# Batch 0's expert probabilities spread through DRAM instead of by picking products, in a fused cross-attention and mixture-of-experts kernel

**Profile.** One profiled execution on the slowest core, in us unless ns is written; L12 is line 12 of the kernel. 1 busy time (PEld: TensorE's weight loads), 2 busy tenths in 40 slices (PEclk: granted clock), 3 DMA queues, 4 the chain that ended last, 5 costly groups with the idle time before them and its releaser, 6 DMA issues.

```text
span 93.2 us, 1532 instructions
## 1 busy us (share of the span) xinstructions
PE 88.8 (95%) x446; PEld 72.6 (78%) x446; DVE 64.3 (69%) x184; ACT 63.0 (68%) x132; POOL 67.5 (72%) x79
## 2 busy tenths in 40 slices
PE   5999999999999999999999999999999999999960
PEld 4698898978878778768887888888888888888940
DVE  2368798889579997547998373966758898665041
ACT  2565577699358699999696662767996959862210
POOL 6868555999967899999975564098698498996000
PEclk9999999999999999999999999999999999999997
DMA  2969970000002850000000005980000020000002
GB/s 66 303 212 372 425 319 11 0 0 0 0 0 83 284 207 0 0 0 0 11 0 0 0 11 183 396 322 0 7 0 0 0 113 0 4 0 0 0 30 83
DMA packets 2776, 8.01 MB, mean 86 GB/s; under 512 B 320, under 2 KB 960, under 8 KB 2768
## 3 DMA queue, kind: packets, MB, share of 16 engines
q1 hardware_dynamic: 2480, 7.70, 22.7%
q10 hardware_dynamic: 288, 0.22, 0.8%
HBM read 7.36 MB, written 0.56 MB: 85 GB/s over the span
## 4 chain that ended last, share of the span: by engine, by line
PE 85%; ACT 8%; issue 2%; DVE 2%; ACTq 0%; DVEq 0%
PE H1a L784 11%; PE H1b L784 11%; PE H2b L784 11%; PE H2a L784 11%; PE Yb L819 4%; PE Yb L823 3%; PE Yb L821 3%; PE Ya L741 3%; PE Ya L821 3%; PE Ya L823 3%; PE Ya L819 3%; ACT w_hi L354 2%; ACT hid_hi L440 2%; ACT x_n L463 1%; PE Yb L758 1%
## 5 line engine op out<-in xcount | busy, mean ns | idle before, releaser
L301 POOL TENSOR_TENSOR hid_lo<-hid,hid_hi 128x512 fp32r<-128x512 f32 x31 | 39.6, 1301 | 10.2 <-ACT hid_hi L440 10.2
L440 ACT ACTIVATE hid_hi<-hid 128x512 fp32r<-128x512 f32 x32 | 19.4, 623 | 2.2 <-DVE hid L610 2.2
L295 POOL TENSOR_TENSOR w_lo<-w_raw,w_hi 128x384 fp32r<-128x384 f32 x16 | 16.2, 1014 | 3.5 <-DVE x_n L549 1.8
L600 DVE TENSOR_TENSOR glu<-silu,H2a 128x512 f32<-128x512 f32 x16 | 11.0, 687 | 9.1 <-ACT silu L434 5.7
L434 ACT ACTIVATE silu<-H1b 128x512 f32<-128x512 f32 x15 | 8.9, 595 | 8.0 <-PE H1b L784 7.7
L600 DVE TENSOR_TENSOR glu<-silu,H2b 128x512 f32<-128x512 f32 x15 | 10.3, 687 | 5.6 <-ACT silu L434 3.8
L434 ACT ACTIVATE silu<-H1a 128x512 f32<-128x512 f32 x16 | 9.4, 590 | 2.9 <-PE H1a L784 2.8
L610 DVE TENSOR_TENSOR hid<-glu,PBa 128x512 f32<-128x512 f32 x16 | 10.9, 681 | 0.1
L610 DVE TENSOR_TENSOR hid<-glu,PBb 128x512 f32<-128x512 f32 x16 | 10.6, 682 | 0.1
L784 PE MATMUL H1a<-x_hi,w_hi 128*128 128x512 f32 (+1 forms) x17 | 6.9, 406 | 0.2 <-ACT x_hi L371 0.2
L784 PE MATMUL H2a<-x_hi,w_hi 128*128 128x512 f32 (+1 forms) x17 | 6.5, 382 | 0.0
(11 more groups left out here) (238 smaller groups left out, 214.5 us busy)
## 6 DMA issues: line engine op xcount, KB each, us to landing
spread_b<-scratch SPq DMA_DIRECT2D x5, 512.0 KB, 4.6
w_raw<-weights SPq DMA_DIRECT2D x3, 768.0 KB, 6.1
w_raw<-weights SPq DMA_DIRECT2D x2, 384.0 KB, 3.7
spread_b<-scratch SPq DMA_DIRECT2D x1, 768.0 KB, 5.7
x_in<-x SPq DMA_DIRECT2D x2, 256.0 KB, 3.3
out<-x_n SPq DMA_DIRECT2D x1, 256.0 KB, 2.0
out<-x_n SPq DMA_DIRECT2D x2, 128.0 KB, 1.7
par_a<-params_a ACTq DMA_DIRECT2D x1, 142.0 KB, 3.2
```

The lines of the kernel that those rows point to most:

```text
L295: pool.tensor_tensor(out=w_lo[:, h], in0=w_raw[:, h], in1=w_hi[:, h], op=ALU.subtract).then_inc(s_wlo, 1)
L301: pool.tensor_tensor(out=hid_lo[:, s % RING], in0=hid[:, s % SHORT], in1=hid_hi[:, s % RING], op=ALU.subtract).then_inc(s_hlo, 1)
L440: act.activation(hid_hi[:, s % RING], hid[:, s % SHORT], ACT.Copy).then_inc(s_hhi, 1)
L600: dve.tensor_tensor(glu[:, s % RING], silu[:, s % SHORT], H2[bank_of(s)][:], ALU.mult).then_inc(s_glu, 1)
```

**Timings so far.**

- median of 3 runs: 94.62 us (94.34 to 94.92)
- profiled execution: 94.97 us, of which the profile's span is 93.2 us
- busy TensorE: 88.8 us (95% of the span)
- busy VectorE: 64.3 us (69%)
- busy ScalarE: 63.0 us (68%)
- busy GpSimd: 67.5 us (72%)
- all of TensorE's waits that the view of waits lists: 1.0, 0.5 and 0.2 us
- the chain that ended last: 85% TensorE, 8% ScalarE

**Computes.**

```python
x = x + tanh(g_xattn[0]) * xattn(layernorm(x), ctx_1024, Wq, bq, Wk, bk, Wv, bv)   # softmax over 77 rows
x = x + tanh(g_ffn[0]) * ffn(layernorm(x), w12, w3, gate_w)

def ffn(x, w12, w3, gate_w):
    scores = einsum('btd,ed->bte', x, gate_w)
    topk_scores, topk_idx = top_k(scores, 2)
    topk_probs = softmax(topk_scores, axis=-1)
    total_probs = sum(one_hot(topk_idx, E) * topk_probs[..., None], axis=-2)
    h12 = einsum('btd,ehd->bteh', x, w12)          # all 8 experts
    h1, h2 = h12[..., :H], h12[..., H:]            # H = 256
    hidden = silu(h1) * h2
    expert_out = einsum('bteh,edh->bted', hidden, w3)
    return sum(total_probs[..., None] * expert_out, axis=-2)
```

**Patch.** The picking matrix, its products and the transposes of the probabilities on TensorE go. VectorE sums the probabilities, transposes them in blocks of 32 by 32, and four stores put them into DRAM; all eight experts of both batches are loaded spread and copied into PSUM by ScalarE. Batch 1's scores no longer come from gated columns of the attention and of x but from small products of the normalised x2 with the gate's weights at step 10, and its sum of exponentials comes from VectorE. Batch 1's norm is applied by VectorE instead of ScalarE. Two roundings of weights (experts' pieces 8 and 9) go from GpSimd to ScalarE. The first down-projection stands behind up-projection 9 instead of 8, and step 16 takes two of them, after which they stand seven steps behind.

```diff
-DOWN_LAG = 8
 SPLIT = 4
 
-PICKED = 3
-PARTS_0 = ((3, 2), (5, 3))
+PARTS_0 = (1, 1, 2, 4)
+PART_OF = [q for q, n in enumerate(PARTS_0) for _ in range(n)]
 LOW_BY_VECTOR = STEPS - 1
-HIGH_BY_POOL = (0, 5, 6, 7, 8, 9)
...
+HIGH_BY_POOL = (0, 5, 6, 7)
...
 def hid_done(s):
 
-    if s < 4:
+    if s < 5:
         return 0
+    if s <= 7:
+        return {5: 1, 6: 2, 7: 4}[s]
...
-def spread_step(g):
-
-    late = {0: 4, 1: 5, 8: 20, 9: 22, 10: 23, 11: 24, 12: 25, 13: 26, 14: 28, 15: 30}
-    return late.get(g, 2 * g + 3 if g < PICKED else 2 * g + 2)
+def down_done(s):
+
+    if s < 9:
+        return 0
+    return s - 8 if s < 16 else s - 7
+
+
+def bring_step(g):
+
+    late = {0: 5, 1: 6, 2: 7, 8: 20, 9: 22, 10: 23, 11: 24, 12: 25, 13: 26, 14: 28, 15: 30}
+    return late.get(g, 2 * g + 2)
...
-            sp.wait_ge(s_row_0, 1)
-            sp.dma_start(scratch_0, prob_row_0[:]).then_inc(s_scratch_0, 16)
-            sp.wait_ge(s_scratch_0, 16)
-            for q, (e, n) in enumerate(PARTS_0):
+
+            def store_probs(b, place, landed):
+                sp.wait_ge(s_pp, b + 1)
+                for q in range(4):
+                    sp.dma_start(place.rearrange("e (i q t) -> q (e i) t", i=T, q=4)[q],
+                                 prob_t[q * P // 4:(q + 1) * P // 4, b]).then_inc(landed, 16)
+                sp.wait_ge(landed, 16 * 4)
+
+            store_probs(0, scratch_0, s_scratch_0)
+            for q, n in enumerate(PARTS_0):
+                e = sum(PARTS_0[:q])
                 sp.dma_start(spread_b[:, e:e + n],
                              scratch_0[e:e + n].unsqueeze(0).broadcast_to([P, n, TOK])).then_inc(s_spread_0[q], 16)
-            sp.wait_ge(s_pc, 2)
-            sp.dma_start(scratch, prob_row[:]).then_inc(s_scratch, 16)
-            sp.wait_ge(s_scratch, 16)
-            sp.wait_ge(s_pb1, E - PICKED)
+            store_probs(1, scratch, s_scratch)
             for q in range(E // 2):
+                sp.wait_ge(s_pb1, 2 * q + 2)
                 sp.dma_start(spread_b[:, 2 * q:2 * q + 2],
                              scratch[2 * q:2 * q + 2].unsqueeze(0).broadcast_to([P, 2, TOK])).then_inc(s_spread[q], 16)
...
+            gate_w = par_b[:, C_GATE:C_GATE + E]
+            pool.wait_ge(s_par_b, 16)
+            pool.tensor_copy(gate_pair[:, 0], gate_w).then_inc(s_gp, 1)
+            pool.wait_ge(s_gp, 1)
+            pool.tensor_tensor(out=gate_pair[:, 1], in0=gate_w, in1=gate_pair[:, 0], op=ALU.subtract).then_inc(s_gp, 1)
...
+                if h == 10:
+                    power(3, 3, slice(0, T))
                 w_low(h)
             low_part(0)
             w_low(11)
-            power(3, 3, slice(0, T))
...
-            def prob_columns(b):
-                act.wait_ge(s_pt, b + 1)
-                if b == 0:
-                    act.activation(prob_col[:], ps_prob[b][:], ACT.Copy).then_inc(s_pc, 1)
-                else:
-                    act.activation(prob_row[:], ps_prob[b][0:E], ACT.Copy).then_inc(s_pc, 1)
-
             def bring(g):
                 e = g % E
-                act.wait_ge(s_spread[e // 2] if g >= E else s_spread_0[e >= PARTS_0[1][0]], 16)
-                act.wait_ge(s_hid, 2 * g - 2)
+                act.wait_ge(s_spread[e // 2] if g >= E else s_spread_0[PART_OF[e]], 16)
+                if g < 2:
+                    act.wait_ge(s_glu, 3)
+                else:
+                    act.wait_ge(s_hid, 2 * g - 2)
                 act.activation(PB[g % 2][:], spread_b[:, e], ACT.Copy).then_inc(s_pb1, 1)
...
-                for g in range(PICKED, HALVES):
-                    if spread_step(g) == s:
+                for g in range(HALVES):
+                    if bring_step(g) == s:
                         bring(g)
                 if s == 0:
                     gap(0)
                 if s == 1:
                     exp_columns(1, 3, 0, T)
+                if s < 9:
+                    for j in range(high_done(s - 1) if s else 0, high_done(s) if s else 0):
+                        hidden_high(j)
                 if 5 + s < HALVES and 5 + s not in HIGH_BY_POOL:
                     w_high(5 + s)
-                if s == 3:
-                    prob_columns(0)
-                if s == 4:
-                    act.wait_ge(s_sum_0, 1)
-                    act.activation(prob_row_0[:], ps_prob[0][0:E], ACT.Copy).then_inc(s_row_0, 1)
-                for j in range(high_done(s - 1) if s else 0, high_done(s) if s else 0):
-                    hidden_high(j)
-                if s in (9, 10):
-                    act.wait_ge(s_nmr, 1)
-                    for i in range(2 * (s - 9), 2 * (s - 9) + 2):
-                        act.activation(x2_n[:, 1, i], x2[:, 1, i], ACT.Identity, bias=shift_n[:, i:i + 1],
-                                       scale=rstd[:, 3, i:i + 1]).then_inc(s_xn, 1)
+                if s >= 9:
+                    for j in range(high_done(s - 1), high_done(s)):
+                        hidden_high(j)
+                if s == 9:
+                    x2_high(1, 2, slice(0, TOK))
                 if s == 12:
-                    x2_high(1, 2, slice(0, TOK))
-                if s == 14:
                     gap(1)
-                if s == 17:
-                    prob_columns(1)
...
-                dve.wait_ge(s_og, 2)
-                dve.reciprocal(e_inv[:, 1], ps_og[1][:, :, E]).then_inc(s_inv, 1)
+                dve.wait_ge(s_exp, 2 * T)
+                chain(dve.reduce_sum(e_sum[:], e_row[:, 1], AX.X))
+                dve.reciprocal(e_inv[:, 1], e_sum[:]).then_inc(s_inv, 1)
...
+            def normalise(b, which_tiles):
+                dve.wait_ge(s_rstd, 5 if b else 3 + which_tiles.start // 2)
+                for i in range(which_tiles.start, which_tiles.stop):
+                    dve.tensor_scalar(x2_n[:, b, i], x2[:, b, i], moments[:, B + b, i, 0:1], rstd[:, B + b, i:i + 1],
+                                      ALU.subtract, ALU.mult).then_inc(s_xn, 1)
...
                 both = pr[b].rearrange("p i r e -> p i e r")
-                if b == 0:
-                    with nc.allow_low_precision(reason="the rounded part; the rest goes to the other half of the pair"):
-                        note(dve.tensor_reduce(prob_pair[:, :, 0:E], both, AX.X, ALU.add))
-                    note(dve.tensor_reduce(prob_0, both, AX.X, ALU.add))
-                    all_noted()
-                    dve.tensor_tensor(prob_pair[:, :, E:2 * E], prob_0, prob_pair[:, :, 0:E].bitcast(F32),
-                                      ALU.subtract).then_inc(s_pp, 1)
-                else:
-                    dve.tensor_reduce(prob_1[:], both, AX.X, ALU.add).then_inc(s_pp, 1)
+                chain(dve.tensor_reduce(prob[:, b].rearrange("p e i -> p i e"), both, AX.X, ALU.add))
+                dve.transpose(prob_t[:, b], prob[:, b].rearrange("p e i -> p (e i)")).then_inc(s_pp, 1)
...
-                if s // 2 < PICKED:
-                    dve.wait_ge(s_pb, s // 2 + 1)
-                else:
-                    dve.wait_ge(s_pb1, s // 2 + 1 - PICKED)
+                dve.wait_ge(s_pb1, s // 2 + 1)
...
+                if s == 2:
+                    inverses_1()
                 if s == 3:
-                    inverses_1()
-                    gate_scores(1)
+                    dve.wait_ge(s_o, 5)
+                    for i in range(T):
+                        residual_tile(1, i)
                 if s == 4:
-                    dve.wait_ge(s_o, 5)
-                    residual_tile(1, 0)
-                    residual_tile(1, 1)
+                    all_noted()
+                    for i in range(T):
+                        part_stats(B + 1, i, x2[:, 1, i])
                 if s == 5:
-                    residual_tile(1, 2)
-                    residual_tile(1, 3)
-                    all_noted()
-                    part_stats(B + 1, 0, x2[:, 1, 0])
-                    part_stats(B + 1, 1, x2[:, 1, 1])
-                if s == 6:
-                    part_stats(B + 1, 2, x2[:, 1, 2])
-                    part_stats(B + 1, 3, x2[:, 1, 3])
                     variances(B + 1, all_tiles)
                 for j in range(hid_done(s - 1) if s else 0, hid_done(s) if s < 28 else 0):
                     hidden_step(j)
-                if s == 8:
-                    dve.wait_ge(s_rstd, 5)
-                    dve.scalar_tensor_tensor(out=shift_n[:], in0=moments[:, B + 1, :, 0], scalar=-1.0, in1=rstd[:, B + 1],
-                                             op0=ALU.mult, op1=ALU.mult).then_inc(s_nmr, 1)
+                if s == 6:
+                    normalise(1, all_tiles)
+                if s == 9:
+                    x2_low(1, 2, slice(0, TOK))
+                if s == 11:
+                    best_two(1)
                 if s == 12:
-                    x2_low(1, 2, slice(0, TOK))
+                    places(1)
                 if s == 13:
-                    best_two(1)
-                if s == 14:
-                    places(1)
-                if s == 15:
```

(126 more changed lines are left out.)

**Estimate beforehand.** TensorE was taken to bound the kernel where the change acts: 2.1 us net of products removed, less 1.0 us lost to the way through DRAM, gives 1.1 us, from 94.62 to 93.5 us, range 92.3 to 94.8.

**After the run.** New time over old: 1.048, so slower.

The changed kernel took 99.25 us (median of 6 runs, 98.72 to 100.41) against 94.56 us for the kernel before: a ratio of 1.048, with a 95% interval of 1.044 to 1.053. It is 4.7 us slower. One of the six runs, 100.41 us, was in a slower state of the chip and is not in the ratio; without it the median is 99.12 us, and the differences from 99.25 us that follow would be 0.13 us smaller. The profiled execution took 99.38 us, its span is 97.6 us.

The account below looks back on a forecast made before the run.

Parts of the forecast that it names:

- 2.1 us saved on TensorE: From about 18 us to the last down-projections: 2.6 us of transposes, gate, picking and summing products out, 0.5 in.
- the way through DRAM: Expert 0's store and load: first load near 24.2, landing near 27.5; up-projections 8 and 9 wait, about 1.0 us lost.
- Small gate-score products come in: At step 10 on TensorE: new products put at 0.5 us, counted against the 2.6 us taken out.
- The rival: Follow-up theory, no chance given: expert 0's late DRAM load causes the loss; copying from resident x gives 95 us or less.

**Why the prediction was wrong.**

**The main cause.** The change moved batch 1's norm from ScalarE to VectorE, as four tensor_scalar instructions at step 6, where GpSimd works without a pause. Each of them lasted until a GpSimd instruction ended: 4.39 us for the four, against 1.11 us with GpSimd held back and nothing else changed. VectorE does its list in order, so the glu of step 7 and the transposes of x2 came late, and TensorE stood for most of 31.5 to 35.5 us. A second wait stands behind that one: the gate-score products, new in step 10, need x2's low part, which ScalarE and VectorE have not finished when TensorE gets there. It does not come from the norm's hole: it was 1.46 us with the norm freed, and 1.40 us with the norm's hole left in and the clock at full. In the profile of the changed kernel the products show no wait there, only their first weight load stands for 0.36 us, because a slower clock stretched TensorE's work ahead of them. The two waits together, with the clock that falls behind them, are 4.8 us: with GpSimd held back alone the kernel took 96.98 us, and with the gate scores two steps later as well 94.41 us, against 99.25 with the whole change and 94.49 for the kernel before.

**The step that failed.** The prediction was 93.5 us: 2.1 us saved on TensorE less 1.0 lost to the way through DRAM. It listed what leaves TensorE and that one wait that could come in its place, and took everything else that the change moves as free. "Small gate-score products come in" was said of their duration (0.5 us), and nothing was said of when x2's low part, which they need, arrives. The norm's new engine was in the diff and was given no line in the sum. The runs showed in their place a norm of 4.39 us instead of 1.11 beside GpSimd, and a wait of about 1.4 us for x2's low part: put at nothing, the two cost 4.8 us.

**What was right.** The way through DRAM came out as forecast: the first load left at 24.25 us (forecast 24.2), the first copy into PSUM started at 27.63 (forecast 27.5), and up-projection 8 waited 1.04 us. With the waits for the norm and for the gate scores off, the first four experts were then copied from a tile long in SBUF (so that they are weighted by x and not by their probabilities), which takes the wait for DRAM away: the time fell from 94.41 to 93.34 us, by 1.07 us, against about 1.0 in the sum. With all three waits off the kernel beats the one before by 1.15 us (93.34 against 94.49). In the changed kernel as it stands the same edit gave more, 1.85 us (99.25 to 97.40): the late copy also holds VectorE back, so the norm began at 30.39 instead of 28.86 us and up-projection 9 at 35.53 instead of 33.50.

**What was too large.** 2.1 us were to come from products taken out. With no wait for DRAM 1.15 us did. The gate scores took 0.81 us from their first record to the next up-projection (39.67 to 40.48 with all three waits off, and 0.91 us in the changed kernel) where 0.5 was put down; waits of 0.17 and 0.28 us for the glu of an earlier step are left between 18 and 87 us, where the kernel before had none. These are about 0.8 of the 0.95 us that are missing. That is worked out and was not tried by itself.

**The rival.** That ScalarE's late first copy is the cause and the rest its echo was tried directly: with the first experts copied from a tile long in SBUF, and nothing else changed, the kernel still took 97.40 us and the norm still 3.90 us.

**Why they wait for each other.** Two edits that have nothing in common free the norm. With GpSimd quiet the tensor_scalars take 0.3 us each. With GpSimd busy over the whole of them, and the norm written as scalar_tensor_tensor with rstd's column read from PSUM, they take 1.12 us for four, too. So neither semaphores nor VectorE's list hold them. That they compete for access to SBUF is the likeliest reading and is argued: this edit changed the form of the instruction and the place of one operand together, and the tensor_scalar too reads only x2 as a large operand. The Trainium skill, "SBUF — State Buffer", section "Who interferes with whom", says that VectorE and GpSimd share a pair of SBUF ports, that tensor_scalar can enter a mode that takes the pair, and that whoever issues first keeps it for the whole instruction while the other blocks. The trace agrees: each of the four ends with a GpSimd instruction, over 1.0 us for work of 0.34; the mode and the ports themselves no run here shows. The kernel before shows the same on small things: the 128x4 product for the norm's shift, with both operands in SBUF, took 0.39 us beside GpSimd's w_lo, and the 128x4 sum for the variances 0.42 us in the prologue beside w_lo and 0.16 us with GpSimd idle.

**The clock.** Behind the norm's hole the granted clock was 0.81 on average from 33 to 42 us, and from about 36.5 to 40 us the matmuls took 0.43 instead of 0.23 us. In the changed kernel this cost nothing that can be seen: its executions at 0.98 for the span took 98.72 to 99.38 us and those at 1.00 took 99.12 and 99.58, since slower matmuls only use up the wait for the gate scores. From the start of up-projection 9 to the gate scores it took 5.91 us at the slower clock, with no wait listed (35.53 to 41.44), and 5.84 us at the full clock, with 1.40 us of waiting (33.50 to 39.34, with the first experts copied from SBUF). Where the norm is freed, the clock falls behind the gate scores' hole and does cost: with GpSimd held back the one execution at 1.00 took 96.27 us and those near 0.98 took 96.83 to 97.39; with rstd's column in PSUM the one at 1.00 took 96.50 us and those near 0.98 took 97.36 to 97.74.

**Not settled.** The place of the first down-projection, step 9 instead of 8, was not tried alone, nor the gate scores two steps later with the norm's hole left in.

**What to carry to other kernels.**

When work moves to VectorE, look at what GpSimd does at that place and at where the operands lie: an instruction of 0.34 us can take as long as GpSimd's instruction beside it. Ordering the two engines took that away here, and so did another form of the instruction with one operand in PSUM. In a list in order, price a moved product by the arrival of its inputs at its new place as well as by its length. Where one wait is found, look for the next one behind it, and in an execution at the full clock: a slower clock can hide a wait. Take them off one after another before you credit either.

**What the runs showed of the hardware.**

A 128x128 tensor_scalar in float32 from SBUF to SBUF took 0.34 us with GpSimd idle, and the scalar_tensor_tensor that it replaced for batch 0 took 0.34 to 0.35 us as well. The new form was no faster alone, and over 1.0 us beside GpSimd. Four stores of 4 KB in pieces of 128 bytes and their landing took 2.76 us from the first issue to the first load behind them (21.49 to 24.25), 1.74 of them issuing, against 1.48 us for one store of 16 KB.
